# Six instead of five of 216 sender columns fetched row by row, split by gangs of 16, and the stores of states issued by ScalarE

## What was changed

Six columns of every nine chunks are fetched by rows instead of five. Of each, SyncE issues six gangs of 16 rows (96) and ScalarE two (32); a chunk of SyncE gets 64 rows instead of 48, and ScalarE 192 rows in nine chunks instead of 208, all of them ahead of the exponentials. ScalarE issues the store of states of chunk c-1 just before its rows; SyncE no longer issues stores. At the start of the kernel, six small weight transfers go from ScalarE's to SyncE's queue, and SyncE waits for all weights before it issues the load of dst and those behind it.

```diff
-PATTERN = [(0, 0), (0, 2), (1, 0), (1, 2), (2, 1)]
+PATTERN = [(0, 0), (0, 2), (1, 0), (1, 2), (2, 0), (2, 2)]
-SHARE = [5, 5, 6, 5, 6]
+SHARE = 6
-SP_ROWS = [(ahead, j, g) for ahead, j in COMING for g in range(SHARE[j])]
-ACT_ROWS = [(ahead, j, h) for ahead, j in COMING for h in range(SHARE[j] * 2, P // HALF)]
+SP_ROWS = [(ahead, j, g) for ahead, j in COMING for g in range(SHARE)]
+ACT_ROWS = [(ahead, j, g) for ahead, j in COMING for g in range(SHARE, P // GANG)]
...
             load(0, 0)
+            sp.dma_start(R["w2g2"][0:F, :], A["L0_gnn_W2"]).then_inc(weights_in, 16)
+            sp.dma_start(R["w2g2"][F:2 * F, :], A["L0_gnn_G2"]).then_inc(weights_in, 16)
+            for k in range(2):
+                rows_k = slice(F * k, F * k + F)
+                sp.dma_start(b2[rows_k, :], column(A["L0_gnn_b2"]), **one).then_inc(weights_in, 16)
+                sp.dma_start(g2[rows_k, :], column(A["L0_gnn_g2"]), **one).then_inc(weights_in, 16)
+            sp.wait_ge(first_in, 16 * FIRST_WEIGHTS)
+            sp.wait_ge(weights_in, 16 * WEIGHTS)
             sp.wait_ge(padded, 2)
...
-                    if not (first and b < 2):
-                        store(c - 2, (b + 1) % B)
                     if first:
                         fetch(0, part(SP_FIRST, b, B))
...
+            def store(c, b):
+                act.wait_ge(rows_ready, (c + 1) * 2)
+                w = width(c)
+                act.dma_start(st_d[:, bass.ds(start(c) * ROW, w * ROW)], rows[b][:, 0:w, :].rearrange("p k f -> p (k f)")).then_inc(stored[b], 16)
...
-                    fetch(ahead_s, lots[b][0:2])
+                    if not (first and b == 0):
+                        store(c - 1, b2)
+                    fetch(ahead_s, lots[b])
                     act.wait_ge(exin_ready, c + 1)
...
-                    fetch(ahead_s, lots[b][2:])
                     act.wait_ge(summed, c + 1)
```

More of the change, by code:

```diff
@@ L55 @@
 GANG = 16
-HALF = GANG // 2
-PATTERN = [(0, 0), (0, 2), (1, 0), (1, 2), (2, 1)]
+PATTERN = [(0, 0), (0, 2), (1, 0), (1, 2), (2, 0), (2, 2)]
 NPICK = len(PATTERN)
@@ L64 @@
 COMING = [divmod(LEAD + k, NPICK) for k in range(NPICK)]
-SP_ROWS = [(ahead, j, g) for ahead, j in COMING for g in range(SHARE[j])]
-ACT_ROWS = [(ahead, j, h) for ahead, j in COMING for h in range(SHARE[j] * 2, P // HALF)]
-SP_FIRST = [(0, j, g) for j in range(LEAD) for g in range(SHARE[j])]
-ACT_FIRST = [(0, j, h) for j in range(LEAD) for h in range(SHARE[j] * 2, P // HALF)]
+SP_ROWS = [(ahead, j, g) for ahead, j in COMING for g in range(SHARE)]
+ACT_ROWS = [(ahead, j, g) for ahead, j in COMING for g in range(SHARE, P // GANG)]
+SP_FIRST = [(0, j, g) for j in range(LEAD) for g in range(SHARE)]
+ACT_FIRST = [(0, j, g) for j in range(LEAD) for g in range(SHARE, P // GANG)]
 BIG = 1e30
@@ L453, in _ @@
                 act.dma_start(R["w1g1"][rows_k, F:2 * F], A["L0_gnn_G1"]).then_inc(first_in, 16)
[L454 to L459, removed]
             act.wait_ge(first_in, 16 * FIRST_WEIGHTS)
@@ L979, in load @@
                 sp.dma_start(rs[b][:, 0:w, :].rearrange("p k f -> p (k f)"), rs_d[:, bass.ds(start(c) * F, w * F)]).then_inc(rs_in[b], 16)
[L981 to L984, removed]
             def registers(name):
@@ L1028, in _ @@
             body(LAST_TWO[1], last=True)
-            store(CA - 2, (CA - 2) % B)
-            store(CA - 1, (CA - 1) % B)
             for b in range(B):
@@ L1095, in mish_tail @@
                 nc.scalar.activation(act_ps(width(c)), narrow(t1, width(c)), ACT.Exp, scale=-1.0).then_inc(r_ready, 1)
+            def store(c, b):
+                act.wait_ge(rows_ready, (c + 1) * 2)
+                w = width(c)
+                act.dma_start(st_d[:, bass.ds(start(c) * ROW, w * ROW)], rows[b][:, 0:w, :].rearrange("p k f -> p (k f)")).then_inc(stored[b], 16)
             def registers(name):
-                return [act.alloc_register(f"{name}_{q}") for q in range(HALF)]
+                return [act.alloc_register(f"{name}_{q}") for q in range(GANG)]
             def fetch(s, pieces):
-                for ahead, j, h in pieces:
+                for ahead, j, g in pieces:
                     m = (s + ahead) * NPICK + j
-                    if h == SHARE[j] * 2 and not (isinstance(m, int) and m < NPICK):
+                    if g == SHARE and not (isinstance(m, int) and m < NPICK):
                         act.wait_ge(placed, m + 1)
                         act.sem_inc(act_turn, 1)
[L1107 to L1112, removed]
+                    rows_at = registers(f"own{'' if isinstance(s, int) else 's'}{ahead}_{j}_{g}")
+                    act.reg_load(rows_at, R["picks"][g:g + 1, bass.ds(m, 1), :].rearrange("a i q -> a (i q)"))
+                    for q in range(GANG):
+                        at = act.snap(rows_at[q], donate=True, min_val=0, max_val=(NN - 1) * 4 * F)
+                        act.dma_start(fetched[j][g * GANG + q:g * GANG + q + 1, :].bitcast(u8), s_bytes[:, bass.ds(at, 4 * F)]).then_inc(fetched_in[j], 16)
             def body(at, last=False):
@@ L1170, in _ @@
             body(LAST_TWO[1], last=True)
+            store(CA - 1, (CA - 1) % B)
         @block.vector
```

## What the kernel has to compute

```python
s_proj = jnp.einsum('nf,fhd->nhd', x, Ws) + bs        # 12500 x 64
r_proj = jnp.einsum('nf,fhd->nhd', x, Wr) + br
se = s_proj[senders]                                  # 412500 rows of 256 bytes
re = r_proj[receivers]
logits = jnp.einsum('ehd,d->eh', mish(se + re), aw) + ab[0]
lmax = jax.ops.segment_max(logits, receivers, num_segments=n)
ex = jnp.exp(logits - lmax[receivers])
denom = jax.ops.segment_sum(ex, receivers, num_segments=n)
alpha = ex / denom[receivers]
out = jax.ops.segment_sum(alpha[..., None] * se, receivers, num_segments=n)
```

## The kernel as it stood

| | us |
|---|---|
| median of 3 runs | 7230.47 (7226.76 to 7233.19) |
| profiled execution, its own time | 7230.06 |
| its span in the trace | 7228.8 |
| VectorE busy | 4324.5 (60%) |
| GpSimd busy | 3589.3 (50%) |
| ScalarE busy | 2902.5 (40%) |
| TensorE busy | 1117.7 (15%), all in the first seven of 40 slices |

### Its profile

The page is one execution under the profiler, slowest core; times in us unless marked ns, Lnnn a source line. Parts: engine busy times, 40 slices in busy tenths (PEclk is TensorE's granted clock), DMA queues, the critical chain, the costliest instruction groups (busy, mean ns, idle before and its releaser), DMA issues. The chain is left out here.

```text
span 7228.8 us, 64454 instructions
## 1 busy us (share of the span) xinstructions
PE 1117.7 (15%) x8383; PEld 509.0 (7%) x8383; DVE 4324.5 (60%) x4065; ACT 2902.5 (40%) x3445; POOL 3589.3 (50%) x3683
## 2 busy tenths in 40 slices
PE   8999992300000000000000000000000000000000
PEld 3444441200000000000000000000000000000000
DVE  7888874345555555555565555555555555555562
ACT  7999992123333333333333333333333333333340
POOL 3444105555554555554555554555555555555555
PEclk9999995555555555555555555555555555555555
DMA  8888882111222222222222222222222222222221
GB/s 228 251 251 251 256 265 70 49 29 49 62 57 55 66 57 56 66 57 55 66 57 56 66 57 55 66 57 56 66 57 56 65 57 56 65 57 56 65 76 45
DMA packets 326140, 630.21 MB, mean 87 GB/s; under 512 B 126683, under 2 KB 130292, under 8 KB 325550
## 3 DMA queue, kind: packets, MB, share of 16 engines
q1 hardware_dynamic: 200862, 501.41, 21.5%
q0 software_dynamic: 117904, 125.12, 9.1%
q10 hardware_dynamic: 7040, 0.89, 0.1%
HBM read 391.97 MB, written 235.04 MB: 87 GB/s over the span
## 5 line engine op out<-in xcount | busy, mean ns | idle before, releaser
L1044 POOL DMA_INDIRECT se<-s_proj,idx x2053 | 1937.5, 944 | 1734.9 <-DVE wse L1238 1135.2
L1044 POOL DMA_INDIRECT r_se<-s_proj,idx x1026 | 968.6, 944 | 878.2 <-DVE wse L1238 578.6
L1185 DVE SCALAR_TENSOR_TENSOR rnew<-held_ps,rs 128x1536 f32<-128x1536 f32 x135 | 373.2, 2765 | 916.0 <-issue 539.1
L1134 ACT ACTIVATE held_ps<-exin 128x96 f32<-128x96 f32 x135 | 34.2, 254 | 2119.6 <-issue 1928.5
L1354 PE MATMUL a_ps<-r_ident,r_state 128*4 128x128 f32 x1 | 0.4, 373 | 5667.6 <-DVE drop L1383 5667.6
L1217 DVE SCALAR_TENSOR_TENSOR work_ps<-work_ps,z 128x1536 f32<-128x1536 f32 x135 | 237.3, 1758 | 599.3 <-ACT work_ps L1095 361.6
L1141 ACT ACTIVATE arows<-mx 128x96 f32<-128x96 f32 x135 | 49.0, 363 | 1218.2 <-DMA states<-arows 1174.1
L490 DVE TENSOR_TENSOR_SCAN sums<-keepb,sums,msg 128x1024 f32<-128x1024 bf16 x201 | 472.5, 2351 | 31.4 <-DVE msg L481 27.4
L1245 DVE TENSOR_TENSOR_SCAN work_ps<-work_ps,wse 128x1632 f32<-128x1632 f32 x135 | 479.1, 3549 | 4.6
L419 ACT ACTIVATE hidden<-h_ps,r_b1g 128x1024 f32<-128x1024 f32 x404 | 458.6, 1135 | 33.0 <-remote 28.9
L1237 DVE COPY wse<-held_ps 128x96 f32<-128x96 f32 x135 | 34.6, 257 | 717.1 <-ACT held_ps L1134 707.1
(11 more groups left out here) (210 smaller groups left out, 5058.2 us busy)
## 6 DMA issues: line engine op xcount, KB each, us to landing
states<-arows SPq DMA_DIRECT2D x133, 864.0 KB
edges<-in_edge_attr SPq DMA_DIRECT2D x202, 512.0 KB, 4.3
sums<-rows SPq DMA_DIRECT2D x402, 256.0 KB
rs<-sums SPq DMA_DIRECT2D x133, 768.0 KB
fetched<-s_proj SPq DMA_DIRECT2D x6304, 0.2 KB
keepb<-keep SPq DMA_DIRECT2D x404, 128.0 KB, 3.2
fetched<-s_proj ACTq DMA_DIRECT2D x3040, 0.2 KB
se<-s_proj,idx POOLq DMA_INDIRECT x2053
```

The source lines that it names most:

```text
L1044: pool.indirect_dma_start(out=se[b][:, k, :], out_offset=None, in_=D["s_proj"], in_offset=bass.IndirectOffsetOnAxis(ap=node[:, k:k + 1], a ...
L1185: nc.vector.scalar_tensor_tensor(new, hold, 1.0, rs[b][:, 0:w, :].rearrange("p k f -> p f k"), ALU.subtract, ALU.mult).then_inc(rnew_ready, 1)
```

## Measured

The edit cost 11.6% of the run time.

The changed kernel takes 8065.25 us (median of 8 runs, 8056.72 to 8074.49) beside 7228.13 us of the kernel before on the same chips (8 runs): a ratio of 1.116, with a 95% interval of 1.1148 to 1.1172. That is 837 us more, outside the predicted range. Spread over the 126 chunks of the loop it is 6.6 us a chunk, where 4 were forecast.

What follows compares the result with a forecast made beforehand. The prediction took SyncE's full queue in the second layer to bound the kernel: 5.6 to 8 us of rows less the store left about 4 us a chunk, 500 us over 126 chunks, 7230 + 500 = 7730 us, range 7050 to 7960.

Steps and rivals of the forecast that it cites:

- SyncE's queue is full, GpSimd has time to spare: Second layer: SyncE issues without gaps, 42.1 us a chunk, while GpSimd stands still 12.5 us a chunk waiting for VectorE.
- Rows are slow while GpSimd gathers, fast in its pause: SyncE's rows take about 1.4 to 2 us each while GpSimd gathers, 0.35 us each in its pause.
- Sixteen more rows in the fast stretch cost 5.6 to 8 us: SyncE's 16 added rows a chunk fall into GpSimd's pause at 0.35 to 0.5 us each, 5.6 to 8 us.
- Taking the store off SyncE gives back 2.6 us a chunk: SyncE's queue saves the store's 0.6 us and perhaps half of the 4.0 us behind it, each chunk.
- The sum: Rows less store leave 3 to 5.5 us a chunk, about 4; over 126 chunks 500 us, so 7730 us.
- ScalarE's rows ahead of the exponentials lengthen the pause by a similar amount: ScalarE issues its store and 16 or 32 rows before the exponentials, lengthening GpSimd's pause similarly rather than hiding SyncE's added time.
- The strongest way to the other side: If ScalarE's 9.7 us wait a chunk for stores holds the period, 3 us less, about 6850 us; faster had chance 0.24.
- The reordered first transfers are worth a few us: At the kernel's start, the reordered first transfers change the time by a few us either way.

## Review

### Why the prediction was wrong

The main cause of the loss: SyncE's queue sets the pace of the second layer. Between 3000 and 6000 us the changed kernel's SyncE starts some 24 of its rows of a chunk during the 29 us in which GpSimd gathers, one in 1.22 us, as the kernel before did (1.20 us); whatever more it has to issue stands in GpSimd's pause, at 0.48 us a row. The change raised its rows from 48 to 64 a chunk, and the chunk went from 41.7 to 48.4 us. With everything else as changed but five columns instead of six, the ratio to the kernel before was 1.035 instead of 1.116; and with half of GpSimd's gathers left out, the same rows gave 0.858. The additional rows account for the larger part, some 4.3 of 6.6 us a chunk. The other 2.3 us came from moving the store of states to ScalarE: with the store put back alone the ratio was 1.0757.

- *SyncE's queue is full, GpSimd has time to spare.* Right. After the change the queue still has no gap over 3.2 us, and GpSimd's pauses grew from 12.8 us (12.5 in the one of its two lines that was read) to 19.7 us.
- *Rows are slow while GpSimd gathers, fast in its pause.* Right, and shown by the run with half the gathers, in which 64 rows went in about 30 us instead of 46 ((66.15 + 24.81 + 46.45) / 3). The Trainium skill, "DMA: Bandwidth & Descriptors", section "Issuing engines are not separate DMA queues", says that transfers issued by ScalarE, SyncE and GpSimd run on the same 16 DMA engines and interleave. The trace fits that in so far as SyncE's rows start every 1.22 us on average beside GpSimd's gathers and every 0.48 us without them. But the 16 DMA engines were busy for a share of only 0.18 between 3000 and 6000 us, so a lack of their time is not shown, and which resource the queues share stays open.
- *Sixteen more rows in the fast stretch cost 5.6 to 8 us.* Too high, but not by much: with the store left on SyncE the six columns cost 7.57% in all, 0.0757 x 7228 / 126 = 4.3 us a chunk. SyncE then fits 30 rows into a gather, not 24.
- *Taking the store off SyncE gives back 2.6 us a chunk (0.6 us of issue and half of the 4.0 us behind it).* This step failed, in its sign. The queue did get the time: the first row of a chunk starts 1.7 us behind the load instead of 5.0 us. But the kernel lost by it. In the changed kernel the move costs 2.3 us a chunk (ratio 1.116 against 1.0757 with the store put back), and in the kernel before, where it was made alone, it also costs 1.4% (0.8 us a chunk). The time that the store takes in the queue was worth nothing: with the store on ScalarE and only the tie put back (ScalarE waiting for one of SyncE's loads at the place where it used to wait for the store) the ratio was 1.0747, equal within the intervals to 1.0757. So what the store did on SyncE was to hold ScalarE, and through it GpSimd's gathers, to one per chunk of SyncE's queue. Without it the gathers bunch: pauses of 9 and 34 us beside each other, 64 rows in 66 or in 25 us, and six rows of SyncE fewer in each gather. That the tie is the cause is shown for six columns; with five it was not put back. And what takes the six rows is not settled: without the tie, 11.8 of ScalarE's own rows start in each gather (730 in 62) instead of 2.3 (149 in 66), so its rows may crowd out SyncE's as well as the bunching. Bunching can do it alone: without any of ScalarE's rows only some 18 of SyncE's rows a chunk started in a gather.
- *The sum.* Measured, 4.3 us for the rows and 2.3 us for the store make 6.6 us a chunk; the forecast had about 6.6 for the rows and took off 2.6. The rows were priced 2.3 us too high and the store 4.9 us too low, and the difference of 2.6 us a chunk, times 126, is 328 of the 335 us between 7730 and 8065 us.
- *ScalarE's rows ahead of the exponentials lengthen the pause by a similar amount.* Not borne out as a cost of its own: without any of ScalarE's rows the kernel became slower still, 1.1766; there the gathers of two chunks ran on end, with pauses of 40 us. With half of every column given to ScalarE it was 1.0856, and there VectorE did wait 20 us a chunk for ScalarE, which stood 33 us in its issuing.
- *The strongest way to the other side: ScalarE's 9.7 us wait for the store holds the period.* The wait did vanish, and nothing was gained; VectorE's wait for the loads of sums, 949 us in 3000, took its place. A wait of ScalarE put in at the same place, 17.9 us a chunk, made the changed kernel faster, from 1.116 to 1.0747.
- *The reordered first transfers are worth a few us.* TensorE's last stand-still, which covers the whole second layer, grew by 828.1 us of the 830.6 us by which the span grew (6495.7 - 5667.6, 8059.4 - 7228.8). What is left for everything outside it is 2.5 us.

Left open: what in the transfers makes a row slow beside a gather, and why only after the first 10 us of a gather, in which 13 rows (the kernel before) to 21 (the changed kernel with the tie put back) start.

### What to carry to other kernels

A queue that only issues transfers shows no busy time; look at its timeline for gaps, and where there are none, count what each chunk puts into it before giving it more. A wait on a late transfer can be what keeps several engines in step: before removing it, ask what will run ahead once it is gone, and what that will collide with. Price extra transfers at the pace of the stretch in which they will really stand, and give no credit for work removed from a stretch that is slow for another reason.

### What was not expected of the hardware

While GpSimd gathers, SyncE's rows of 256 bytes do not slow down at once. In the changed kernel 16 rows start in the first 10 us of a gather, and then 2.9, 2.0 and 1.7 in each following 5 us, 1.7 to 3 us a row; in gathers that run on for 58 us it stays at 1.6 to 2.0 rows in 5 us. In the pauses two queues together are quicker than one: SyncE alone, in the kernel without ScalarE's rows, starts one in 0.48 us; counting the rows of both queues it is one in 0.31 us with six columns and the store on SyncE, where ScalarE's rows stand in the pause, and one in 0.39 us in the changed kernel, where more than half of them stand in the gather. And a kernel with fewer transfers (without ScalarE's rows) was 5.4% slower than the one that has them (1.1766 / 1.116).
